# Two token halves per weight tile in the feed-forward matmuls of a macaron block

### What is the reference?

```python
# x: (16, 2048, 1024) f32; w_gate, w_up: (3072, 1024) int32; w_down: (1024, 3072) int32
def ffn(x):                       # weights are multiplied by 1/127
    gate = jnp.einsum('bsd,hd->bsh', x, wg)
    up = jnp.einsum('bsd,hd->bsh', x, wu)
    return jnp.einsum('bsh,dh->bsd', jax.nn.silu(gate) * up, wd)

x = x + 0.5 * ffn(layernorm(x))
x = x + attention(layernorm(x))   # 16 heads of 64, softmax over all 2048 tokens
x = x + 0.5 * ffn(layernorm(x))
return x
```

### What was edited?

In gate and up, one operation now does both token halves (th) of a hidden chunk with each weight tile, first for gate (into PS0 columns 1024 to 2047), then for up (into PS1 columns 0 to 1023). In down, one operation does both output halves (oh) of a token tile with each tile of hsb; the operation depends on both evacuations of the tile before.

```diff
--- before.py
+++ after.py
@@ -423,45 +423,59 @@
                         deps=[slab_dep] + wready[1], inc=ph.ld(f"u{sl}"), n=16)
                     for hcl in range(2):
                         hc = hc2 * 2 + hcl
+
+                        def g_fn(e, hcl=hcl, sl=sl):
+                            for dc in range(8):
+                                lg = wslg[:, sl * 2048 + dc * 256 + hcl * 128:
+                                          sl * 2048 + dc * 256 + (hcl + 1) * 128]
+                                for th in range(2):
+                                    inst = e.matmul(
+                                        PS0[:, 1024 + th * 512: 1536 + th * 512],
+                                        lg,
+                                        xnfm[:, dc * 1024 + th * 512:
+                                             dc * 1024 + (th + 1) * 512],
+                                        start=(dc == 0), stop=(dc == 7))
+                            return inst
+
+                        def u_fn(e, hcl=hcl, sl=sl):
+                            for dc in range(8):
+                                lu = wslu[:, sl * 2048 + dc * 256 + hcl * 128:
+                                          sl * 2048 + dc * 256 + (hcl + 1) * 128]
+                                for th in range(2):
+                                    inst = e.matmul(
+                                        PS1[:, th * 512:(th + 1) * 512],
+                                        lu,
+                                        xnfm[:, dc * 1024 + th * 512:
+                                             dc * 1024 + (th + 1) * 512],
+                                        start=(dc == 0), stop=(dc == 7))
+                            return inst
+
+                        t_g = ph.op("tensor", g_fn,
+                                    deps=[t_lg, grp_ev_h[1],
+                                          t_silu.get((g, hc * 2 - 2)),
+                                          t_silu.get((g, hc * 2 - 1))],
+                                    inc="mm")
+                        t_u = ph.op("tensor", u_fn,
+                                    deps=[t_lu, grp_ev_h[1],
+                                          t_hmul.get((g, hc * 2 - 2)),
+                                          t_hmul.get((g, hc * 2 - 1))],
+                                    inc="mm")
+                        t_gu_mm[(g, hc2, hcl, 1)] = t_u
+                        gu_last[g] = t_u
                         for th in range(2):
                             k = hc * 2 + th
-                            par = k % 2
-                            gview = PS0[:, 1024:1536] if par == 0 else PS1[:, 0:512]
-                            uview = PS0[:, 1536:2048] if par == 0 else PS1[:, 512:1024]
-
-                            def gu_fn(e, hcl=hcl, th=th, sl=sl, gview=gview, uview=uview):
-                                for dc in range(8):
-                                    lg = wslg[:, sl * 2048 + dc * 256 + hcl * 128:
-                                              sl * 2048 + dc * 256 + (hcl + 1) * 128]
-                                    rhs = xnfm[:, dc * 1024 + th * 512:
-                                               dc * 1024 + (th + 1) * 512]
-                                    e.matmul(gview, lg, rhs, start=(dc == 0), stop=(dc == 7))
-                                for dc in range(8):
-                                    lu = wslu[:, sl * 2048 + dc * 256 + hcl * 128:
-                                              sl * 2048 + dc * 256 + (hcl + 1) * 128]
-                                    rhs = xnfm[:, dc * 1024 + th * 512:
-                                               dc * 1024 + (th + 1) * 512]
-                                    inst = e.matmul(uview, lu, rhs, start=(dc == 0), stop=(dc == 7))
-                                return inst
-
-                            t_mmgu = ph.op("tensor", gu_fn,
-                                           deps=[t_lg, t_lu, grp_ev_h[th],
-                                                 t_silu.get((g, k - 2)),
-                                                 t_hmul.get((g, k - 2))],
-                                           inc="mm")
-                            t_gu_mm[(g, hc2, hcl, th)] = t_mmgu
-                            gu_last[g] = t_mmgu
                             t_silu[(g, k)] = ph.op(
-                                "scalar", lambda e, gview=gview, th=th: e.activation(
-                                    sgb[:, (th % 2) * 512:(th % 2 + 1) * 512],
-                                    gview, AF.Silu),
-                                deps=[t_mmgu, t_hmul.get((g, k - 2)),
-                                      t_silu.get((g, k - 2))], inc="sc")
+                                "scalar", lambda e, th=th: e.activation(
+                                    sgb[:, th * 512:(th + 1) * 512],
+                                    PS0[:, 1024 + th * 512: 1536 + th * 512], AF.Silu),
+                                deps=[t_g, t_silu.get((g, k - 2)),
+                                      t_hmul.get((g, k - 2))], inc="sc")
                             t_hmul[(g, k)] = ph.op(
-                                "vector", lambda e, uview=uview, hc=hc, th=th: e.tensor_mul(
+                                "vector", lambda e, hc=hc, th=th: e.tensor_mul(
                                     hsb[:, hc * 1024 + th * 512: hc * 1024 + (th + 1) * 512],
-                                    uview, sgb[:, (th % 2) * 512:(th % 2 + 1) * 512]),
-                                deps=[t_silu[(g, k)], t_mmgu,
+                                    PS1[:, th * 512:(th + 1) * 512],
+                                    sgb[:, th * 512:(th + 1) * 512]),
+                                deps=[t_silu[(g, k)], t_u,
                                       t_down.get((g - 1, 7, 1))], inc="ev")
 
                 hmul_done = t_hmul[(g, 47)]
@@ -474,34 +488,37 @@
 
                 for ti in range(8):
                     tt = g * 8 + ti
-                    for oh in range(2):
-                        dview = PS1[:, 1024 + oh * 512: 1536 + oh * 512]
-
-                        def dn_fn(e, ti=ti, oh=oh, dview=dview):
-                            for hc in range(24):
+
+                    def dn_fn(e, ti=ti):
+                        for hc in range(24):
+                            lh = hsb[:, hc * 1024 + ti * 128: hc * 1024 + (ti + 1) * 128]
+                            for oh in range(2):
                                 inst = e.matmul(
-                                    dview,
-                                    hsb[:, hc * 1024 + ti * 128: hc * 1024 + (ti + 1) * 128],
+                                    PS1[:, 1024 + oh * 512: 1536 + oh * 512],
+                                    lh,
                                     wdsb[:, hc * 1024 + oh * 512: hc * 1024 + (oh + 1) * 512],
                                     start=(hc == 0), stop=(hc == 23))
-                            return inst
-
-                        t_down[(g, ti, oh)] = ph.op(
-                            "tensor", dn_fn,
-                            deps=[hmul_done, t_wd if (g == 0) else None,
-                                  t_stt.get((g, ti - 1, oh)),
-                                  t_stt.get((g - 1, 7, oh))],
-                            inc="mm")
+                        return inst
+
+                    t_dn = ph.op(
+                        "tensor", dn_fn,
+                        deps=[hmul_done, t_wd if (g == 0) else None,
+                              t_stt.get((g, ti - 1, 0)), t_stt.get((g, ti - 1, 1)),
+                              t_stt.get((g - 1, 7, 0)), t_stt.get((g - 1, 7, 1))],
+                        inc="mm")
+                    t_down[(g, ti, 0)] = t_dn
+                    t_down[(g, ti, 1)] = t_dn
+                    for oh in range(2):
                         xom = 1 if with_prep else 2
                         t_stt[(g, ti, oh)] = ph.op(
-                            "vector", lambda e, ti=ti, oh=oh, dview=dview, xom=xom: e.scalar_tensor_tensor(
+                            "vector", lambda e, ti=ti, oh=oh, xom=xom: e.scalar_tensor_tensor(
                                 out=x1o[:, (ti % xom) * 1024 + oh * 512:
                                         (ti % xom) * 1024 + (oh + 1) * 512],
-                                in0=dview, scalar=0.5,
+                                in0=PS1[:, 1024 + oh * 512: 1536 + oh * 512], scalar=0.5,
                                 in1=xst[:, ((g * 8 + ti) % nslots) * 1024 + oh * 512:
                                         ((g * 8 + ti) % nslots) * 1024 + (oh + 1) * 512],
                                 op0=ALU.mult, op1=ALU.add),
-                            deps=[t_down[(g, ti, oh)],
+                            deps=[t_dn,
                                   t_store[tt - xom] if tt >= xom else None],
                             inc="ev")
```

### What does the profiler show before the change?

How to read it: one execution, slowest core, us unless ns; L and a number is a source line. 1 busy time by engine, 2 the same in 40 slices (tenths; PEclk the granted TensorE clock), 3 DMA queues, 4 the chain that set the end, 5 groups by cost and what they waited for, 6 DMA issues and landing times. The chain is left out here.

```text
span 4416.5 us, 57515 instructions; the slowest of 8 cores (4386.3 to 4416.5 us)
## 1 busy us (share of the span) xinstructions
PE 3435.9 (78%) x22790; PEld 1643.5 (37%) x22790; DVE 1048.1 (24%) x1686; ACT 1423.8 (32%) x1704; POOL 142.7 (3%) x267
## 2 busy tenths in 40 slices
PE   3369799487776674997996979948777676499799
PEld 2234344232243342443443434423224343244344
DVE  3431211233301112212213121123330111221321
ACT  0021110100299995111102111010029999511110
POOL 2200000100000000000000000010000000000000
PEclk9979899788899997998997989978889999799899
DMA  8934321500001112233303332150000111223320
GB/s 234 280 95 115 96 67 48 120 23 10 20 2 39 40 39 77 67 115 86 77 39 96 115 95 67 48 124 20 10 20 2 39 40 39 77 67 117 84 77 39
DMA packets 264661, 316.22 MB, mean 72 GB/s; under 512 B 8904, under 2 KB 205512, under 8 KB 263376
## 3 DMA queue, kind: packets, MB, share of 16 engines
q1 hardware_dynamic: 238160, 230.74, 19.0%
q0 software_dynamic: 26240, 81.80, 6.0%
HBM read 255.89 MB, written 69.21 MB: 74 GB/s over the span
## 5 line engine op out<-in xcount | busy, mean ns | idle before, releaser
L902 ACT ACTIVATE att_eS<-PS,cb 128x1024 bf16<-128x1024 f32 x1024 | 1032.7, 1207 | 12.6 <-PE PS L888 12.5
L888 PE MATMUL PS<-Q,K 64*128 64x512 bf16 x2048 | 425.3, 406 | 305.0 <-ACT att_eS L902 294.0
L438 PE MATMUL PS<-cs_xnfm,cs_wslg 128*128 128x512 bf16 x1536 | 369.8, 384 | 0.0
L438 PE MATMUL PS<-a1s_xnfm,a1s_wslg 128*128 128x512 bf16 x1536 | 369.6, 384 | 0.0
L819 PE MATMUL PS<-V,att_eS 128*128 128x65 bf16 x8192 | 359.3, 200 | 11.0 <-DVE att_x2b L851 10.5
L444 PE MATMUL PS<-a1s_xnfm,a1s_wslu 128*128 128x512 bf16 x1536 | 363.6, 380 | 0.0
L444 PE MATMUL PS<-cs_xnfm,cs_wslu 128*128 128x512 bf16 x1536 | 363.6, 380 | 0.0
L819 PEld LDWEIGHTS PS<-V,att_eS 128*128 128x128 bf16 x8192 | 297.5, 101 | 135.9 <-issue 135.9
L482 PE MATMUL PS<-cs_wdsb,cs_hsb 128*128 128x512 bf16 x1536 | 333.8, 380 | 8.7 <-DVE cs_hsb L461 5.5
L482 PE MATMUL PS<-a1s_wdsb,a1s_hsb 128*128 128x512 bf16 x1536 | 333.8, 380 | 7.7 <-DVE a1s_hsb L461 5.5
L888 PEld LDWEIGHTS PS<-Q,K 64*128 64x128 bf16 x2048 | 126.3, 94 | 503.6 <-issue 448.5
(11 more groups left out here) (109 smaller groups left out, 2112.6 us busy)
## 6 DMA issues: line engine op xcount, KB each, us to landing
a1s_wslg<-wgT SPq DMA_DIRECT2D x48, 512.0 KB, 5.1
a1s_wslu<-wuT SPq DMA_DIRECT2D x48, 512.0 KB, 6.6
cs_wslg<-wgT SPq DMA_DIRECT2D x48, 512.0 KB, 5.3
cs_wslu<-wuT SPq DMA_DIRECT2D x48, 512.0 KB, 6.7
a1s_xst<-L_attn_x SPq DMA_DIRECT2D x32, 512.0 KB, 6.7
x1s<-a1s_xo POOLq DMA_DIRECT2D x32, 512.0 KB, 4.5
a2s_xst<-x1s SPq DMA_DIRECT2D x32, 512.0 KB, 4.4
att_x1q<-x1s SPq DMA_DIRECT2D x8, 2048.0 KB
```

The lines of the kernel that those rows point to most:

```text
L438: e.matmul(gview, lg, rhs, start=(dc == 0), stop=(dc == 7))
L888: inst = e.matmul(PS0[:, pp + par * 512: pp + (par + 1) * 512], K_sb[64 * par:64 * par + 64, hp * 2048 + r * 128: hp * 2048 + (r + 1) * 12 ...
L902: "scalar", lambda e, hp=hp, r=r, buf=buf, pp=pp: e.activation(expS[:, buf + r * 1024: buf + (r + 1) * 1024], PS0[:, pp:pp + 1024], AF.Exp ...
```

### How fast was the old version?

| | before |
|---|---|
| median of 3 runs | 4410.78 us |
| the profiled execution's own time | 4418.07 us |
| its span in the trace (core 6, the slowest) | 4416.5 us |
| TensorE matmul busy | 3435.9 us, 78% of the span, 22790 matmuls |
| TensorE weight load busy | 1643.5 us, 37%, 22790 loads |
| VectorE busy | 1048.1 us, 24% |
| ScalarE busy | 1423.8 us, 32% |
| mean granted TensorE clock, core 6 | 0.910 |

### Did it help?

Slower: a run takes 2.8% more time than it did.

The changed kernel took 4532.86 us (median of 10 runs, lowest 4528.86) against 4411.1 us for the kernel before (median of 10). The ratio is 1.0278, with a 95% interval of 1.0266 to 1.0291: slower by 122 us. Its slowest core is core 0.

What follows compares the result with a forecast made beforehand. TensorE was taken to set the pace in the FFN stages. To 4411 us came 110 us of down waits, 9 us at group starts and 6 us of later last evacuations: 4536 us, predicted as 4535 us, range 4508 to 4585.

Steps and rivals of the forecast that it cites:

- 56 waits for both evacuations: In down, each next token tile waits until both PSUM halves are emptied: 1.97 us, 7 times in 8 groups, 110 us.
- gate waits for the last copy, and the last evacuation comes later, 8 groups: At group starts the first gate pass waits for the last xnfm copy, 9 us; later last evacuations add 6 us.
- gate and up passes: In gate and up nothing new is waited for: SiLUs run under the up pass, multiplies under the next gate pass.
- gate and up to down: Before down TensorE idles 1.81 us for an ACT and a DVE operation; no change to this wait was priced.
- a lower clock after the waits: In down, TensorE's clock might fall after every wait, at 1.7 us each: 95 us more, 4631 us in all.
- No price for the order of the matmuls: In the FFN matmuls weight loads already overlap, so two matmuls sharing weights save almost nothing.
- the forecast's upward risk: TensorE's clock falling after every wait in down, 1.7 us each: 95 us more, 4631 us.

### Why was the prediction right?

The forecast was 4535 us, and 4532.86 us was measured. The main cause is the one it named. Before, VectorE emptied one PSUM half of a token tile while TensorE filled the other. The changed kernel uses the same pair of banks but fills both halves to the same moment, so TensorE has to wait at each of 56 tile boundaries until VectorE has emptied both. The trace shows 56 such waits, 90.0 us in all; with the pipeline's refill (a matmul is recorded with 0.38 us but one starts every 0.216 us) they are 99 us of the 122. The proof is the run that kept the new order of the matmuls and gave down four banks: 4429 us, 0.52% over the kernel before (0.32 to 0.72), with no such wait. With the down part of the change alone the kernel took 4514 us, with the gate and up part alone 4417 to 4425 us. The mechanism was right; that the total came out within 2 us is in part luck, since the waits were priced 11 us too high and some 9 us fell elsewhere.

Term by term, on the same core (core 0) of one execution before and one after:

| term | forecast | measured |
|---|---|---|
| 56 waits for both evacuations | 56 x 1.97 = 110 us | down 664.3 to 763.2 us: 99 us, 1.77 us each |
| gate waits for the last copy, and the last evacuation comes later, 8 groups | 8 x (1.15 + 0.7) = 15 us | 1.8 to 2.2 us at each of the 4 turns between two groups of a phase; for all 8 groups an estimate from these, 15 to 17 us |
| gate and up passes | 0 | 1343.2 us before and after: 0 (mean of the 8 cores 1340.6 and 1342.0) |
| gate and up to down | 0 | waits of 1.54 and 1.65 us where they were 1.81 and 1.92: 2 us less in all (one of the 8 waited for wd instead, 1.89 us) |
| a lower clock after the waits | a risk of up to 95 us, not in the sum | 0 of 56 on cores 0 and 3, 1 of 56 (1.7 us) on each of the six others |

- **The wait was set too long by 0.2 us.** The forecast took it from the 1.81 us wait that a SiLU and a multiply cause between up and down. Two evacuations back to back take 1.29 us, not 2 x 0.69, and VectorE starts 0.11 us after the matmuls' end, where ScalarE took 0.20 us. With 0.14 us to the next matmul, 0.11 + 1.29 + 0.14 = 1.54 us, and 1.61 us on average. The error of 11 us is small beside the step itself, which was right.
- **The group starts, 15 us.** The two halves of this term were measured apart: with the gate and up part alone the 4 turns are 1.1 us longer than before on the mean of the cores (forecast 1.15), with the down part alone 0.75 us (forecast 0.7).
- **No price for the order of the matmuls.** The forecast said that two matmuls which share a weight tile save almost nothing. The count of weight loads stayed at 22790 and the matmuls start every 0.216 us in both kernels: neither gain nor loss.
- **The clock.** The forecast left the clock at full speed, because it had held after a wait of 1.81 us and had fallen after one of 2.19 us (for a DMA). It held after all waits of 1.5 to 1.6 us and fell once, after the one of 1.96 us, on six cores. With every evacuation done twice the waits were 3.1 to 3.2 us, and on the slowest core the clock fell after 25 of 56 of them, 40 us more. Had the evacuations been twice as long, the forecast's upward risk would have been paid in part.
- **What is not accounted for.** The terms give 99 + 16 - 2 = 113 us of the 122. In the two traces the mean span of the 8 cores grew by 113.7 us (4399.3 to 4513.0), but the execution after was 9 us faster than its kernel's median and the one before 7 us slower, so the traces don't hold the whole 122 us. Single cores scatter more. Core 0 grew by 130.3 us, and its stretch from the end of one sequence's first FFN to the gate of its second, which holds QKV and attention, took 962.1 us before and 974.0 us after, of which the change explains about 2 us (the later last evacuation and the wait for the copy). The same stretch took 962.1 to 969.1 us on the 8 cores before and 962.4 to 973.6 us with the down part alone; no cause is given for it. The gate and up part alone cost 17 us (9 to 24), where its group starts account for 11, less the 2 us won before down.

### What carries over to other kernels?

An operation that fills two PSUM banks to the same moment must alternate between two pairs, or the accumulator's double buffering is gone even though as many banks are in use. Here that brought the kernel from 2.78% over the kernel before back to 0.52% over it: the repair removed the loss, and there was no gain behind it. The price can be read before the change: the time from the last matmul through both evacuations to the next matmul, here 1.6 us, plus the 0.16 us by which a matmul's recorded 0.38 us exceeds the 0.216 us between starts, times the number of waits (56). Where weight loads are already hidden, as here, regrouping matmuls by weight tile has nothing to win (22790 loads before and after, and a start every 0.216 us in both), so it has to be free everywhere else.

### What did the runs show of the hardware?

- Two VectorE operations of 0.69 us each on separate PSUM banks, back to back, took 1.29 us together; two SiLUs of 0.60 us took 1.08 us. The second overlaps the first by about 0.1 us in both.
- Waits of the same length don't always have the same effect on TensorE's clock. With every evacuation done twice, after 3.20 us some tiles of 48 matmuls took 10.52 us and others 12.21 us, in the same stretch. In the changed kernel none fell after 1.5 to 1.6 us on any core; after a wait of 1.96 us that each core has once, the tile took 12.21 us on six cores and 10.52 us on cores 0 and 3. Two rows of one execution, first core 4, then core 0:

```profile
748.13 12.21 PE L496 MATMUL PS<-a1s_wdsb,a1s_hsb 128*128 128x512 bf16 x47 [1.96 <-DVE a1s_xo L514]
752.67 10.52 PE L496 MATMUL PS<-a1s_wdsb,a1s_hsb 128*128 128x512 bf16 x48 [1.96 <-DVE a1s_xo L514]
```

- In the kernel before, waits of 1.8 to 1.93 us in front of down cost no clock on any core, and the four longer ones (2.19 and 3.20 us on core 6, 2.59 and 2.38 us on core 7) cost 1.6 to 1.7 us each.
- Changing the PSUM bank at every matmul, in gate, up and down, left the start-to-start time at 0.216 us.
